# Row sums moved into the stages that complete the rows, gate products into the normalisation, and rank sums onto TensorE

### What is the reference?

```python
def _layernorm(x, axis=-1, eps=1e-05):
    m = jnp.mean(x, axis=axis, keepdims=True)
    v = jnp.var(x, axis=axis, keepdims=True)
    return (x - m) / jnp.sqrt(v + eps)
...
    x = x + _L0_xattn_ref(_layernorm(x, axis=-1), ctx_1024, ...)      # convolution kernels, causal attention
    x = x + _L0_ffn_ref(_layernorm(x, axis=-1), ...)                  # quantised
    x = x + _L1_xattn_ref(ctx_1024, _layernorm(x, axis=-1), ...)      # latents
    x = x + _L1_ffn_ref(_layernorm(x, axis=-1), ...)                  # routed, 8 experts, capacity 320
    x = x + _L2_xattn_ref(_layernorm(x, axis=-1), ctx_1024, ...)
    x = x + _L2_ffn_ref(_layernorm(x, axis=-1), ...)                  # gated by top-p, all 8 experts
    x = x + _L3_xattn_ref(_layernorm(x, axis=-1), ctx_1024, ...)
    x = x + _L3_ffn_ref(_layernorm(x, axis=-1), ...)                  # routed, 8 experts
```

```python
    expert_idx = jnp.argmax(probs, axis=-1)
    mask1 = jax.nn.one_hot(expert_idx, E, dtype=tokens.dtype)
    pos = (jnp.cumsum(mask1, axis=0) - 1.0).astype(jnp.int32)
```

### What does the change do?

The row sums go from the normalisation into the stage that adds the last term to a row, in all normalisations but the first; the sums lie in a buffer that outlives the stages. The normalisation's loops are unrolled, and it transposes straight from the normalised rows where those are kept. In the three networks with a gate, the gate products run inside the normalisation, two tiles behind the transposes. The ranks and totals of the routed rows are accumulated in PSUM by bf16 products with a matrix of ones, where VectorE added tile after tile. The zeros of both sorted buffers are stored in the first attention stage.

```diff
-def layernorm_stage(nc, env, tag, src, dst_tok=None, dst_T=None, ahead=None, ahead_pool=None):
+def layernorm_stage(nc, env, tag, src, dst_tok=None, dst_T=None, ahead=None, counted=True, gates=None):
...
+            if not counted:
+                row_stats(nc, dve, st, src, TILES, stats)
+            merge_stats(nc, step, mean[:], var[:], stats, D)
...
-            def tile(t, u, reuse):
-                if dst_T is not None and reuse:
-                    dve.wait_ge(transposed, t - (RING - 1))
-                for out, done in ((turn[:, u, :], normed), (tile_of(dst_tok, t), kept)) if both else (
-                        (turn[:, u, :] if dst_tok is None else tile_of(dst_tok, t), normed),):
-                    nc.vector.tensor_scalar(out, tile_of(src, t), mean[:, bass.ds(t, 1)], rstd[:, bass.ds(t, 1)],
-                                            ALU.subtract, ALU.mult).then_inc(done, 1)
-
...
+            for t in range(TILES):
+                if dst_tok is None and t >= RING:
+                    dve.wait_ge(transposed, t - RING + 1)
+                nc.vector.tensor_scalar(rows(t), src[:, t, :], mean[:, t:t + 1], rstd[:, t:t + 1],
+                                        ALU.subtract, ALU.mult).then_inc(normed, 1)
...
+                def gate(t):
+                    weights, loaded, value, bank, done = gates
+                    pe.wait_ge(evacuated, t + 1)
+                    if t == 0:
+                        pe.wait_ge(loaded, value)
+                    for c in range(DC):
+                        last = nc.tensor.matmul(bank[:, t * E:(t + 1) * E], dst_T[:, c, t * P:(t + 1) * P], weights[:, c, :],
+                                                start=c == 0, stop=c == DC - 1)
+                    if t == TILES - 1:
+                        last.then_inc(done, 1)
+
+                for t in range(TILES):
                     pe.wait_ge(normed, t + 1)
-                    if reuse:
-                        pe.wait_ge(evacuated, t - (RING - 1))
+                    if t >= RING:
+                        pe.wait_ge(evacuated, t - RING + 1)
                     for c in range(DC):
-                        last = nc.tensor.transpose(turned[:, u, c * P:(c + 1) * P], turn[:, u, c * P:(c + 1) * P],
+                        last = nc.tensor.transpose(turned[:, t % RING, c * P:(c + 1) * P], rows(t)[:, c * P:(c + 1) * P],
                                                    env.ident[:])
                     last.then_inc(transposed, 1)
-
-                for u in range(UNROLL):
-                    tile(u, u % RING, u >= RING)
-                with pe.Fori(1, TILES // UNROLL) as i:
-                    for u in range(UNROLL):
-                        tile(UNROLL * i + u, u % RING, True)
+                    if gates is not None and t >= 2:
+                        gate(t - 2)
+                if gates is not None:
+                    for t in range(TILES - 2, TILES):
+                        gate(t)
...
+            def sum_row(t):
+                dve.wait_ge(added, t + 1)
+                nc.vector.bn_stats(env.stats[:, t, :], env.x[:, t, :]).then_inc(summed, 1)
+
             for t in range(TILES):
                 dve.wait_ge(biased, t + 1)
                 dve.wait_ge(y_done, t + 1)
                 nc.vector.tensor_tensor(env.x[:, t, :], env.x[:, t, :], y_ps[:, t % RING, 0:D], ALU.add).then_inc(added, 1)
+                if t:
+                    sum_row(t - 1)
+            sum_row(TILES - 1)
+            dve.wait_ge(summed, TILES)
...
+        for rows, kept in zip(env.sorted_x, env.zero_stored):
+            sp.dma_start(rows.rearrange("(j p) d -> p j d", p=P),
+                         env.zero[:].unsqueeze(1).to_broadcast([P, NT, D])).then_inc(kept, 16)
         sp.wait_ge(zeroed, 2)
...
-            for t in range(TILES):
-                nc.vector.bn_stats(tile_of(stats, t), tile_of(env.x, t)).then_inc(counted, 1)
...
+            if n >= 2:
+                sum_row(n - 2)
         add(TPB - 1)
+        for n in range(TPB - 2, TPB):
+            sum_row(n)
+        dve.wait_ge(summed, TPB)
...
-        sp.wait_ge(zero_made, 1)
-        sp.dma_start(sorted_x.rearrange("(j p) d -> p j d", p=P),
-                     zero[:].unsqueeze(1).to_broadcast([P, NT, D])).then_inc(zero_stored, 16)
...
-    layernorm_stage(nc, env, tag + "l", env.x, dst_tok=xn, dst_T=xnT, ahead=load, ahead_pool=zeros)
...
+    lg_ps, lg_done = st.ps("lg_ps", [P, 512]), st.sem("lg_done")
+    layernorm_stage(nc, env, tag + "l", env.x, dst_tok=xn, dst_T=xnT, ahead=load,
+                    gates=(gate, gate_loaded, 16, lg_ps, lg_done))
+    upto, all_ones = st.sb("upto", [P, P], BF16), st.sb("all_ones", [P, P], BF16)
...
-        pe.wait_ge(gate_loaded, 16)
+        pe.wait_ge(hot_ready, 1)
+        pe.wait_ge(consts, 5)
         for t in range(TILES):
-            for c in range(DC):
-                last = nc.tensor.matmul(lg_ps[:, t * E:(t + 1) * E], xnT[:, c, t * P:(t + 1) * P], gate[:, c, :],
-                                        start=c == 0, stop=c == DC - 1)
-        last.then_inc(lg_done, 1)
-        pe.wait_ge(hot_ready, 1)
-        pe.wait_ge(consts, 3)
-        hot2 = hot[:].rearrange("p t e -> p (t e)")
-        nc.tensor.matmul(cum_ps[:, 0:TILES * E], upto[:], hot2, start=True, stop=True)
-        nc.tensor.matmul(tot_ps[:, 0:TILES * E], env.ones[:], hot2, start=True, stop=True).then_inc(counted, 1)
+            nc.tensor.matmul(tot_ps[:, 0:E], all_ones[:], hot[:, t, :], start=t == 0, stop=t == TILES - 1)
+        nc.tensor.matmul(place_ps[:, 0:TILES * E], upto[:], hot[:].rearrange("p t e -> p (t e)"), start=True, stop=False)
+        for t in range(TILES - 1):
+            later = TILES - 1 - t
+            last = nc.tensor.matmul(place_ps[:, (t + 1) * E:TILES * E].rearrange("p (t e) -> p t e", e=E), all_ones[:],
+                                    hot[:, t:t + 1, :].to_broadcast([P, later, E]), start=False, stop=later == 1)
+        last.then_inc(counted, 1)
...
-        step(nc.vector.tensor_copy(count[:], te(tot_ps)))
-        step(nc.vector.memset(off[:, 0, :], 0.0))
-        for t in range(1, TILES):
-            tt(off[:, t, :], off[:, t - 1, :], count[:, t - 1, :], ALU.add)
-        tt(per[0][:], off[:, TILES - 1, :], count[:, TILES - 1, :], ALU.add)
-
-        ts(per[1][:], per[0][:], 1.0 / P, (P - 1.0) / P - 0.5 + 0.5 / P, ALU.mult, ALU.add)
-        ts(per[1][:], per[1][:], ROUND, -ROUND, ALU.add, ALU.add)
-        step(nc.vector.tensor_copy(per[2][:, 0:1], per[1][:, 0:1]))
-        for e in range(1, E):
-            tt(per[2][:, e:e + 1], per[2][:, e - 1:e], per[1][:, e:e + 1], ALU.add)
-        tt(per[3][:], per[2][:], per[1][:], ALU.subtract)
-        ts(per[3][:], per[3][:], float(P), -1.0, ALU.mult, ALU.add)
-
-        tt(place[:], off[:], te(cum_ps), ALU.add)
-        tt(cand[:], place[:], over_t(per[3]), ALU.add)
+        ts(whole[:], tot_ps[:, 0:E], 1.0 / P, (P - 1.0) / P - 0.5 + 0.5 / P, ALU.mult, ALU.add)
+        ts(whole[:], whole[:], ROUND, -ROUND, ALU.add, ALU.add)
+        tt(upto_e[:], whole[:].unsqueeze(1).to_broadcast([P, E, E]), lower[:], ALU.mult)
+        step(nc.vector.tensor_reduce(per[0][:], upto_e[:], AX_X, ALU.add))
+        tt(per[1][:], per[0][:], whole[:], ALU.subtract)
+        ts(per[1][:], per[1][:], float(P), -1.0, ALU.mult, ALU.add)
+
+        tt(cand[:], te(place_ps), over_t(per[1]), ALU.add)
...
+            if out is None:
+                dve.wait_ge(added, t + 1)
+                nc.vector.bn_stats(env.stats[:, t, :], env.x[:, t, :]).then_inc(summed, 1)
...
+    def load(sp):
+        sp.dma_start(wr[:], w("Wr").rearrange("(c p) e -> p c e", p=P)).then_inc(wr_loaded, 16)
+        sp.dma_start(br[:], w("br").partition_broadcast(P)).then_inc(b_loaded, 16)
+        sp.dma_start(b2[:], w("b2")).then_inc(b_loaded, 16)
+        load_raw(sp, 0)
+
+    layernorm_stage(nc, env, tag + "l", env.x, dst_T=xnT, ahead=load, gates=(wr, wr_loaded, 16, lg_ps, lg_done))
...
-        pe.wait_ge(loaded, 48)
-        for t in range(TILES):
-            for c in range(DC):
-                last = nc.tensor.matmul(lg_ps[:, t * E:(t + 1) * E], xnT[:, c, t * P:(t + 1) * P], wr[:, c, :],
-                                        start=c == 0, stop=c == DC - 1)
-        last.then_inc(lg_done, 1)
...
+        def sum_row(i, k, q):
+            t = k % CHUNKS * CT + q
+            dve.wait_ge(y_added, CT * (STEPS * i + k) + (q + 1 + CT))
+            nc.vector.bn_stats(env.stats[:, t, :], env.x[:, t, :]).then_inc(summed, 1)
...
+                    if last and k >= CHUNKS:
+                        sum_row(i, k, q)
```

More of the change, by code:

```diff
@@ L101, in _ @@
             nc.gpsimd.memset(env.eps[:], LN_EPS).then_inc(made, 1)
+            nc.gpsimd.memset(env.zero[:], 0.0).then_inc(made, 1)
             pool.wait_ge(zeroed, 1)
@@ L104, in _, with row_stats @@
                                     pattern=[[-1, P]], channel_multiplier=1).then_inc(made, 1)
-def row_stats(nc, dve, st, step, src, n, mean, var, stats):
```

(58 more changed lines are left out.)

68 lines of the change are left out of this document (31 added, 37 removed).

### What does the profiler show before the change?

How to read it: one execution, slowest core, us unless ns; L and a number is a source line. 1 busy time by engine, 2 the same in 40 slices (tenths; PEclk the granted TensorE clock), 3 DMA queues, 4 the chain that set the end, 5 groups by cost and what they waited for, 6 DMA issues and landing times. The chain is left out here.

```text
span 3629.9 us, 69392 instructions
## 1 busy us (share of the span) xinstructions
PE 2963.2 (82%) x26889; PEld 2098.1 (58%) x26890; DVE 2131.5 (59%) x3170; ACT 1875.2 (52%) x2831; POOL 1281.7 (35%) x931
## 2 busy tenths in 40 slices
PE   3969998463388999979997595876999999978596
PEld 2756666233245666536665595663666666656495
DVE  3868886676587775677774223645444454366322
ACT  2428887143256877448874011643555555446121
POOL 1329998000116877128874212530000000035112
PEclk6759998686699999989998697987999999989598
DMA  2421110100012221012222511010000000042712
GB/s 70 162 83 55 55 55 26 61 0 0 30 29 40 50 59 36 1 40 54 50 53 67 206 38 39 13 29 24 24 25 24 24 24 24 1 95 55 250 35 68
DMA packets 217448, 188.56 MB, mean 52 GB/s; under 512 B 126739, under 2 KB 176767, under 8 KB 216255
## 3 DMA queue, kind: packets, MB, share of 16 engines
q1 hardware_dynamic: 211870, 169.97, 16.3%
q0 software_dynamic: 5280, 14.42, 1.2%
HBM read 110.37 MB, written 36.64 MB: 40 GB/s over the span
## 5 line engine op out<-in xcount | busy, mean ns | idle before, releaser
L2246 POOL TENSOR_TENSOR lta_p_lo<-lta_p,lta_p_hi 128x1024 f16<-128x1024 f32 x256 | 539.0, 2135 | 220.9 <-DVE lta_p_hi L2369 220.9
L2441 ACT ACTIVATE lta_p<-lta_banks,lt_gmax 128x512 f32<-128x512 f32 x512 | 323.7, 682 | 113.2 <-PE lta_banks L2284 108.5
L2352 DVE TENSOR_REDUCE lta_s_ps<-lta_s_ps 128x1 f32<-128x1101 f32 x240 | 314.1, 1309 | 106.9 <-PE lta_s_ps L2263 106.9
L3444 PE MATMUL m2e_h_ps<-m2e_x,m2e_w 128*128 128x512 f16 x1536 | 355.4, 382 | 23.6 <-DVE m2e_w L3549 19.0
L3456 PE MATMUL m2e_y_ps<-m2e_w,m2e_hT 128*128 128x256 f16 x3072 | 355.7, 273 | 0.0
L3554 DVE TENSOR_TENSOR m2e_hT<-m2e_h,m2e_hT 128x512 f16<-128x512 f32 x256 | 177.3, 692 | 302.1 <-ACT m2e_hT L3497 300.6
L3497 ACT ACTIVATE m2e_h<-m2e_h_ps,m2e_h_bias,m2e_h_scale 128x512 f32<-128x512 f32 x256 | 199.2, 778 | 284.7 <-PE m2e_h_ps L3444 261.6
L3456 PEld LDWEIGHTS m2e_y_ps<-m2e_w,m2e_hT 128*128 128x128 f16 x3072 | 300.6, 98 | 61.9 <-issue 1.0
L973 POOL TENSOR_TENSOR c0a_tri_p_lo<-c0a_tri_p,c0a_tri_p_hi 128x1024 f16<-128x1024 f32 (+2 forms) x192 | 285.6, 1526 | 61.6 <-DVE c0a_tri_p_hi L1146 60.8
L3444 PEld LDWEIGHTS m2e_h_ps<-m2e_x,m2e_w 128*128 128x128 f16 x1536 | 150.8, 98 | 182.1 <-DVE m2e_w L3549 19.7
L1217 ACT ACTIVATE c0a_tri_p<-c0a_banks,c_size 128x512 f32<-128x512 f32 (+3 forms) x384 | 208.3, 576 | 45.4 <-PE c0a_banks L1041 35.1
(11 more groups left out here) (738 smaller groups left out, 6648.0 us busy)
## 6 DMA issues: line engine op xcount, KB each, us to landing
m_w<-in_L_ffn_w_dram SPq DMA_DIRECT2D x4, 8192.0 KB, 44.2
m_raw<-in_L_ffn_W_dram SPq DMA_DIRECT2D x16, 1024.0 KB, 6.3
lta_q<-ltb_qT SPq DMA_DIRECT2D x96, 128.0 KB, 2.4
c_side<-in_fside_Bx16xSxS_dram SPq DMA_DIRECT2D x16, 616.0 KB, 4.7
c0a_tri_q<-c_near SPq DMA_DIRECT2D x96, 96.0 KB
c0a_tri_k<-c_mixed SPq DMA_DIRECT2D x96, 96.0 KB
lta_k<-ltb_kT SPq DMA_DIRECT2D x64, 137.6 KB, 2.5
lt_vh<-ltb_v SPq DMA_DIRECT2D x64, 128.0 KB
```

The lines of the kernel that those rows point to most:

```text
L2246: nc.gpsimd.tensor_tensor(p_lo[:, slot, :], p32[:, p32_slot(h, j), :], p_hi[:, slot, :], ALU.subtract).then_inc(rested, 1)
L2352: nc.vector.tensor_reduce(ntop_of(h)[:, n:n + 1], scores(h, n), AX_X, ALU.max, negate=True).then_inc(top_ready, 1)
L2441: nc.scalar.activation(p32[0:rows, slot, c * 512:(c + 1) * 512], t_ps[0:rows, c, :], ACT.Exp, bias=bias, scale=p["gmax"][0:rows, 0:1]).the ...
L3444: last = nc.tensor.matmul(h_ps[:, f % RING, :], w1[:, v, a, c, f * P:(f + 1) * P], x16[:, b, c, n * CHUNK:(n + 1) * CHUNK], start=c == 0 a ...
```

### What were the times without the change?

| | |
|---|---|
| time, median of 3 runs (lowest to highest) | 3633.22 us (3631.27 to 3639.58) |
| the profiled execution's own time | 3631.52 us |
| its span | 3629.9 us |
| TensorE matmul busy | 2963.2 us (82%) |
| VectorE busy | 2131.5 us (59%) |
| ScalarE busy | 1875.2 us (52%) |
| GpSimd busy | 1281.7 us (35%) |
| granted TensorE clock, mean | 0.884 |

### Did it help?

The edit saved 1.7% of the run time.

The changed kernel takes 3574.47 us (median of 4 runs, 3571.26 to 3578.01) against 3634.47 us before (4 runs): ratio 0.9834, 95% interval 0.9817 to 0.9851, 60 us less. The profiled execution took 3578.01 us, the longest of the four.

The account below looks back on a forecast made before the run. VectorE's chain was taken to bound the stage boundaries. Gains of 31.5 us (row sums), 15 (gate products) and 3 (ranks) made 49.5, taken as 46 for unseen waits: 3587 us, range 3572 to 3604.

Parts of the forecast that it names:

- Nothing else can start until the rows are summed and normalised: At the boundaries between stages: VectorE's chain of sums and normalisation is the path; basis of the 31.5 us for row sums.
- 4.4 us taken for a stage exchange: Between the normalisation's transposes and the gate products: 4.4 us of stage exchange, expected to stay after interleaving.
- The row sums, as a whole: Normalisations: sums hide in VectorE's idle time of the stage before; mostly 5 us each, latent normalisation 3, 31.5 us in all.
- The early zero store rides where transfers have room; weights were not last: Zero stores moved to the first attention: transfers have room, weights were not last before the experts; no gain counted.
- Gate products: Three gated stages: products interleaved with transposes, 25 against 28.5 us; 4 us each, some 3 more in the gated one, 15 us.
- Ranks: Routed networks: two serial VectorE sums of 2.98 and 1.52 us go, 32 small products replace two; 1.5 us each, 3 in all.
- At the slow clock they give back about 3 us: Ranks in the routed networks: the 32 small products replacing two give back about 3 us of the VectorE sums removed.

### Why was the prediction 12.5 us too high?

Predicted were 3587 us, in a range from 3572 to 3604; measured were 3574.47, near its lower end.

The main cause of the 60 us is that work was taken out of the stage boundaries, the row sums above all: moved alone into the kernel before they gave 24 us, and put back into the changed kernel they cost 32. In the two routed networks this pays only because the zero stores no longer stand ahead of the expert weights; storing the zeros there again cost 14 us. The ranks put back cost 7 us, the gate products nothing. That is 53 of the 60 us. The single write of the normalised rows was not put back by itself, so its share is not measured.

"Nothing else can start until the rows are summed and normalised" was right at the five other boundaries and failed in the two routed networks. In the last one the stage ended when SyncE had issued the expert weights: in the kernel before the last issue ended at 3372.55 us and the next stage began at 3373.63, while ScalarE's last copy of transposed rows had ended at 3369.77. With the row sums alone, that copy ended at 3343.19 and the next stage still began at 3352.91, 0.86 us after the last issue. In the first routed network the copy was last by only 0.7 us, so the issue held the stage as soon as the sums were moved. The step that failed is the reading of the wait: of the 4.4 us taken for a stage exchange, 2.8 us were SyncE's issue alone and about 1 us was exchange.

The row sums, as a whole, were sized right: 31.5 us were predicted, and 32 us were measured by putting them back. Part of this is luck. The boundaries in the trace account for some 28 us, and without the early zero stores the sums gave only 24. They hid in VectorE's idle time of the projection as told, and the latent stage gained 3.1 us against 3.

"The early zero store rides where transfers have room; weights were not last" was the term that was missed most: it stood at nothing and was worth 14 us. The weights were indeed not last in the kernel before: in the last routed network they had landed by 3414 us, and the experts' stage began at 3424.10. But the term looked only at when they landed, and not at when they were issued, nor at what becomes last once the rest is shorter. In the kernel before the early stores alone gave almost nothing (ratio 0.9992, interval 0.9982 to 1.0002); together with the moved sums they shortened the stretch from last added row to first expert weight copy, in the last network, from 75.4 to 67.8 us. In the changed kernel the experts start when the scattered rows have landed, and in the last network these are held up by the weights (8.4 us from the last scatter to the first weight copy, 5.6 before); with the zeros ahead of the weights again, the first weight copy waited for the weights themselves and the stretches grew by 6.1 and 7.2 us.

The Trainium skill, "DMA: Bandwidth & Descriptors", section "Issuing engines are not separate DMA queues", says that transfers started by different engines share the same 16 engines, and that the time to initiate one is usually small beside the transfer. The first half agrees with the trace: scattered rows issued by GpSimd, while the weights ran, reached the experts 8.4 us after their last issue, and 6.0 us after it with the ranks put back, where the last scatter was issued 3.8 us later after the weights. The second half does not hold here: in the kernel before, issuing the second half of the weights took 12.05 us in the last routed network, against a median of 44.2 us to landing.

Gate products: 4 us each and 3 more in the gated network were predicted, with the stage exchange left as it was. The stretch from the root of the normalisation to the softmax shortened by 6.1, 8.7 and 4.5 us, more than told, because the last products end only 0.77 us ahead of the next stage. But putting the products back cost nothing (ratio 0.9836 against 0.9834, each give or take 0.0017, or 6 us). The step that failed is that a shorter stretch was taken for a shorter kernel, and that it was put down to the products. In the first routed network 5.0 of the 6.1 us stay with the products put back: the transposes, from rows that are written once, take 5.60 us there in place of 10.38. In the gated network the products interleaved with the transposes ran at the granted clock of 0.50 for 19 us, while apart they took 10.32 us at a mean of 0.70, against 13.82 us at 0.50 in the kernel before. And in the last routed network 3.0 of the 5.1 us saved go to waiting behind the weights. The gated network's earlier loads were not undone: the wait ahead of its products fell from 4.88 to 1.32 us, near the 3 us told.

Ranks: the mechanism was right and the term mis-sized. "At the slow clock they give back about 3 us" was wrong: the 32 bf16 products took 1.5 us at a granted clock of 0.50, against 1.2 us for the two float32 products, so the chain fell by 4.7 us and not 1.5. Putting the ranks back cost 4.3 and 2.6 us in the stretches of the two routed networks.

Two sizes nearly met by accident in the sum: 15 us for gate products that are worth nothing by themselves, and nothing for zero stores that are worth 14. The loss of 5.9 us in the first attention was not foreseen; it goes with a granted clock of 0.50 where the kernel before had 0.79 and 0.67. Of the six profiled kernels with the early stores, two lost 5.7 and 6.8 us there by length, one 2.9, and three less than 0.5; of the four without them none lost more than 2 us. Whether the stores make the loss likelier stays open.

### What carries over to other kernels?

At a stage exchange, look for the engine whose last instruction ends just ahead of it, and count the queue's issues among them: a blocked DMA issue holds a barrier like any computation. Before a chain is shortened, ask what comes last once it is shorter, and move that too; here the moved row sums alone, and the early zero stores alone, left the routed networks as they were or within 3 us of it, and both together gave 5 to 8 us in each. A change made of several parts is judged by putting each back, for a stretch that shrinks in the trace may be due to another part, or be lost again at the next wait.

### What was not expected of the hardware?

- Issuing the two halves of the weights, 8 MB each, from SyncE took 0.43 and 10.78 us in the last routed network of the changed kernel, and 7.85 and 12.05 us behind 2.9 MB of zeros in the kernel before: an issue is not free when much stands ahead of it.
- TensorE, busy 18.99 of 19.00 us with float32 products 8 columns wide and transposes, was granted 0.50 (1.2 GHz) throughout in the gated network. The same products alone, right behind 6 us of transposes, had a mean of 0.70 in a window of 11 us there, and 0.50 in the last routed network.
- Sixteen bf16 products 8 columns wide took 0.59 us in all, 32 float32 ones (64 records) 13.8 us, both at a granted clock of 0.50.
